# Mixer's batches in a new order, its first norm and constants moved into the expert stage, and products that nobody reads in TensorE's waits

**Profile.** One profiled execution on the slowest core, in us unless ns is written; L12 is line 12 of the kernel. 1 busy time (PEld: TensorE's weight loads), 2 busy tenths in 40 slices (PEclk: granted clock), 3 DMA queues, 4 the chain that ended last, 5 costly groups with the idle time before them and its releaser, 6 DMA issues. The chain is left out here.

```text
span 3210.4 us, 58010 instructions
## 1 busy us (share of the span) xinstructions
PE 3007.8 (94%) x19318; PEld 1851.8 (58%) x19318; DVE 2189.5 (68%) x6661; ACT 1564.2 (49%) x3534; POOL 1207.6 (38%) x1525
## 2 busy tenths in 40 slices
PE   6799999999998995899999999999999968999996
PEld 3566766666665673344444444444444327888886
DVE  6777777777763324678888888888888852445545
ACT  3456556565652112466666666666666631111111
POOL 2123223232234113233444444444443243455554
PEclk8899999999999997899999999999999989999998
DMA  8111010010122981221222222222222207999995
GB/s 290 6 37 60 33 64 33 33 64 33 51 82 98 318 280 35 59 62 56 74 74 77 77 77 77 77 77 77 77 77 73 79 33 215 241 274 273 273 267 159
DMA packets 290912, 354.82 MB, mean 111 GB/s; under 512 B 49855, under 2 KB 240178, under 8 KB 290624
## 3 DMA queue, kind: packets, MB, share of 16 engines
q1 hardware_dynamic: 261632, 313.41, 30.9%
q0 software_dynamic: 28464, 34.71, 5.0%
q10 hardware_dynamic: 544, 3.15, 0.3%
HBM read 234.16 MB, written 122.34 MB: 111 GB/s over the span
## 5 line engine op out<-in xcount | busy, mean ns | idle before, releaser
L2859 DVE TENSOR_REDUCE negmax<-psum 128x1 f32<-128x512 f32 x1024 | 669.3, 684 | 123.0 <-PE psum L3416 117.8
L2476 ACT ACTIVATE pT<-psum 128x512 f32<-128x512 f32 x1024 | 576.8, 600 | 254.9 <-PE psum L3443 221.4
L3416 PE MATMUL psum<-k_stack,q_stack 96*128 96x512 bf16 x1024 | 356.0, 388 | 11.1 <-DVE negmax L2859 8.0
L3443 PE MATMUL psum<-q_stack,k_stack 99*128 99x512 bf16 x1024 | 347.6, 381 | 8.9 <-ACT pT L2476 6.2
L4040 POOL DMA_INDIRECT src_rows<-ye,place x142 | 222.4, 1566 | 283.4 <-DVE ye L4092 221.3
L944 ACT ACTIVATE probs<-probs,negmax 128x256 f32<-128x256 f32 x512 | 252.8, 495 | 124.4 <-DVE negmax L1035 122.7
L4057 ACT ACTIVATE actT_x<-psum 128x512 f32<-128x512 f32 x142 | 84.8, 597 | 440.0 <-PE psum L4182 440.0
L3457 PE MATMUL psum<-pT,v_tile 128*32 128x512 f32 x2048 | 272.5, 604 | 1.6 <-ACT pT L2476 1.0
L4182 PE MATMUL psum<-xT_x,w_x 128*128 128x256 f32 x1136 | 258.2, 381 | 1.2 <-DVE xT_x L4067 1.2
L4194 PE MATMUL psum<-w_x,actT_x 128*128 128x256 f32 x1136 | 256.6, 380 | 0.0
L1035 DVE CUSTOM_DVE_ANT_0 probs<-psum,band_mask 128x256 f32<-128x256 f32 x512 | 181.4, 421 | 104.5 <-PE psum L1308 104.1
(11 more groups left out here) (410 smaller groups left out, 5592.5 us busy)
## 6 DMA issues: line engine op xcount, KB each, us to landing
w_x<-in_L_ffn_w_dram SPq DMA_DIRECT2D x142, 512.0 KB, 5.2
w_e<-in_L_ffn_w_dram SPq DMA_DIRECT2D x46, 1024.0 KB, 6.4
q_stacks<-q_part SPq DMA_DIRECT2D x192, 128.0 KB
q_stack<-q_stacks SPq DMA_DIRECT2D x64, 384.0 KB, 3.7
padded<-w_e SPq DMA_DIRECT2D x32, 650.0 KB, 6.0
xe<-padded SPq DMA_DIRECT2D x71, 260.0 KB, 5.4
gate_rows<-mods SPq DMA_DIRECT2D x66, 256.0 KB, 5.4
src_e<-src_rows SPq DMA_DIRECT2D x30, 512.0 KB, 6.5
```

The costliest lines, as they stand in the source:

```text
L2476: act.activation(pT[:, 4 * (s % 2) + r, :], bank(m, 2 + n % 2), ACT.Exp, scale=float(DHQ) ** -0.5)\
L2859: dve.tensor_reduce(negmax[:, p // REP, h:h + 1], bank(m, max_bank(b, 16 * g + p)), AX.X, ALU.max, negate=True).then_inc(max_read, 1)
L3416: pe.matmul(bank(m, max_bank(b, 16 * g + p)), q_stack[0:K_SCORE, h, t * P:(t + 1) * P], k_stack[0:K_SCORE, g, :], start=True, stop=True).t ...
L3443: pe.matmul(bank(m, 2 + n % 2), k_stack[:, g, kc * P:(kc + 1) * P], q_stack[:, REP * g + r, :], start=True, stop=True).then_inc(sT_done, 1)
```

**Old kernel.**

- time, median of 3: 3214.14 us (3205.98 to 3215.07)
- profiled execution, its own time: 3212.12 us
- profiled execution, span in the trace: 3210.4 us
- TensorE busy: 3007.8 us, 94%
- VectorE / ScalarE / GpSimd busy: 68% / 49% / 38%
- mean granted TensorE clock: 0.971

**Computes.**

```python
x = x + ga * local_attention(modulated_norm(x))          # layer 0
x = x + gb * experts0(modulated_norm(x))                 # routed part: 1,024 tokens, then a bias for every token
x = x + ga * linear_attention(modulated_norm(x))         # layer 1, the mixer
h = modulated_norm(x)
src = rms(h + gqa(h)); src = rms(src + moe(src))         # 8 experts, top 2, capacity 2,560 rows each
x = x + gb * src
```

**Modification.** The mixer, and the block after it, take the batches in the order 2, 3, 4, 0, 1, 5 to 15; batches 2 and 3 have no rows of layer 0's routed experts. The sums for batches 0 and 1 are both made inside the mixer, by VectorE, between its first steps. The weight of a row is now applied in the expert block when the row is copied out of PSUM (`copy_out`; three small VectorE instructions a tile more in `place_rows`). The norm of the mixer's first batch is issued in VectorE's program of the expert block, after the second last tile's `copy_out` and ahead of the last tile's `copy_hidden`. The constants are made by GpSimd between scatters, the waits for them in the mixer go. TensorE gets products that nobody reads (`keep_busy`, 128x512 each): 4 after the last expert tile, 2 ahead of each of the first two `key_values_sum`, 1 in the first `transpose_o1`, and 8 after the mixer's last product.

```diff
+BATCH = (2, 3, 4, 0, 1) + tuple(range(5, B))
...
-                dve.memset(expert_norm[g][:, :, D + 2:D + 4], 0.0)
+                dve.tensor_copy(expert_norm[g][:, :, D + 2:D + 4],
+                                m.route_w0[:, g * (NT * TOPK):(g + 1) * (NT * TOPK)].rearrange("p (t k) -> p t k", k=TOPK))
...
-            for u in range(2):
-                sp.wait_ge(sent[u], 16 * ((NTILE0 + 1 - u) // 2))
-            for j in range(NT // 2):
-                sp.dma_start(got[:, 2 * j:2 * j + 2, :, :].rearrange("p t k d -> p t (k d)"),
-                             chosen_out0[2 * j * P * TOPK:(2 * j + 2) * P * TOPK, :]
-                             .rearrange("(t p k) d -> p t (k d)", p=P, k=TOPK)).then_inc(got_in[j], 16)
...
+            def plain_constants():
+                pool.memset(m.ln_eps[:, :], LN_EPS).then_inc(consts, 1)
+                pool.memset(m.norm_eps[:, :], EPS_NORM).then_inc(consts, 1)
+                pool.memset(m.ones_bf[:, :], 1.0).then_inc(consts, 1)
+                pool.memset(m.load_before[:, :, :], 0.0).then_inc(consts, 1)
+                pool.memset(m.gate_cols[:, :, :], 0.0).then_inc(consts, 1)
+                pool.memset(m.max_part[:, :], 0.0).then_inc(consts, 1)
+                pool.iota(m.expert_i[:, :], [[1, E]], base=0, channel_multiplier=0).then_inc(consts, 1)
+
+                pool.iota(m.token_i[:, :], [[P, 2 * NT]], base=-2 * S, channel_multiplier=1).then_inc(consts, 1)
+                pool.memset(m.v_one[:, :, :, :], 1.0).then_inc(consts, 1)
...
+                if i == 3:
+                    plain_constants()
+                if i == 5:
+                    mask_rows()
+                if i == 7:
+                    mask_columns()
+                if i == NTILE0 - 5:
+                    pool.wait_ge(consts, 10)
+                    pool.wait_ge(m.mixer_w_in, 16 * MIXER_LOADS)
+                    pool.tensor_copy(m.gate_cols[:, :, 0:E], m.gate_w[:, :, :]).then_inc(consts, 1)
...
+                dve.tensor_scalar(ys[:, i % 2, :], bank(m, 4 + i % 2)[:, 0:D], weight[:, i % 2:i % 2 + 1], None,
+                                  ALU.mult).then_inc(y_ready, 1)
...
+                u = slice(i % 2, i % 2 + 1)
+                dve.tensor_tensor(change[:, u], xs[:, i % WB0, D + 3:D + 4], xs[:, i % WB0, D + 2:D + 3], ALU.subtract)\
+                    .then_inc(change_ready, 1)
+                dve.scalar_tensor_tensor(out=second[:, u], in0=xs[:, i % WB0, D + 1:D + 2],
                                          scalar=float(-P * i), in1=m.token0[:, NTL:NTL + 1], op0=ALU.add,
                                          op1=ALU.not_equal).then_inc(second_ready, 1)
                 dve.wait_ge(second_ready, i + 1)
-                dve.tensor_tensor(place[:, i % 2:i % 2 + 1], second[:, i % 2:i % 2 + 1], xs[:, i % WB0, D:D + 1], ALU.add)\
-                    .then_inc(place_ready, 1)
+                dve.wait_ge(change_ready, 2 * i + 1)
+                dve.tensor_tensor(change[:, u], change[:, u], second[:, u], ALU.mult).then_inc(change_ready, 1)
+                dve.wait_ge(change_ready, 2 * i + 2)
+                dve.tensor_tensor(weight[:, u], change[:, u], xs[:, i % WB0, D + 2:D + 3], ALU.add)\
+                    .then_inc(weight_ready, 1)
+                dve.tensor_tensor(place[:, u], second[:, u], xs[:, i % WB0, D:D + 1], ALU.add).then_inc(place_ready, 1)
...
+            def mixer_norm():
+
+                step = Steps(dve, m.norm0_s, (B + NG) * LN_STEPS, LN_STEPS)
+                emit_layernorm(dve, step, m, [m.x[:, (BATCH[0] * NT + t) * D:(BATCH[0] * NT + t + 1) * D] for t in range(NT)],
+                               m.xn0_ready, None, all_rows_read)
+                step.close()
+
+            def all_rows_read():
+                dve.wait_ge(xT_done, NTILE0)
 
             copy_rows(0)
             copy_rows(1)
@@ -1698,17 +1765,10 @@
                 if i + 2 < NTILE0:
                     copy_rows(i + 2)
                 copy_out(i)
-
-            step = Steps(dve, dve_s, 0, 0)
-            dve.wait_ge(rows2_in, 16 * NG)
-            for t in range(NT):
-                dve.wait_ge(got_in[t // 2], 16)
-                dve.wait_ge(first_ready, t + 1)
-                step(dve.scalar_tensor_tensor(out=bank(m, t)[:, 0:D], in0=got[:, t, 1, :],
-                                              scalar=m.route_w0[:, t * TOPK + 1:t * TOPK + 2], in1=bank(m, t)[:, 0:D],
-                                              op0=ALU.mult, op1=ALU.add))
-                step.settle()
-                dve.tensor_tensor(acc[:, t, :], bank(m, t)[:, 0:D], rows2[:, 0, 0, :], ALU.mult).then_inc(gated, 1)
+                if i == 8:
+                    dve.memset(m.k_stack[K_SCORE:K_FULL, :, :], 1.0)
+                if i == NTILE0 - 2:
+                    mixer_norm()
...
+            pe.wait_ge(m.mixer_w_in, 16 * MIXER_LOADS)
+            keep_busy(pe, m, 0, 4)
+
+
+def keep_busy(pe, m, at, n):
+
+
+    for _ in range(n):
+        pe.matmul(bank(m, at), m.ident[:, :], m.wq1[:, :, :].rearrange("p c n -> p (c n)"), start=True, stop=True)
...
+            for g in range(ROWS_MOE0 // S):
+                sp.dma_start(expert_gate[g], mods_dram[0, g, 2:3, :].partition_broadcast(P)).then_inc(got_in[g], 16)
...
+            for u in range(2):
+                sp.wait_ge(m.sent0[u], 16 * ((NTILE0 + 1 - u) // 2))
+            for g in range(ROWS_MOE0 // S):
+                sp.dma_start(got[g].rearrange("p t k d -> p t (k d)"), chosen_out0[g * S * TOPK:(g + 1) * S * TOPK, :]
+                             .rearrange("(t p k) d -> p t (k d)", p=P, k=TOPK)).then_inc(got_in[g], 16)
             for b in range(-3, -1):
...
+            def add_experts(g):
+
+                step = Steps(dve, sum_s, 1 + 6 * g, 6)
+                dve.wait_ge(got_in[g], 32)
+                first, gate = got[g][:, :, 0, :], expert_gate[g]
+                for h in range(2):
+                    half = first[:, 2 * h:2 * h + 2, :]
+                    step(dve.tensor_tensor(half, half, got[g][:, 2 * h:2 * h + 2, 1, :], ALU.add))
                     step.settle()
-                    step(dve.tensor_tensor(acc1[:, t, :], acc1[:, t, :], gate1, ALU.mult))
+                    step(dve.tensor_tensor(half, half, gate.to_broadcast([P, 2, D]), ALU.mult))
                     step.settle()
-                    step(dve.tensor_tensor(x_tile(1, t), x_tile(1, t), acc1[:, t, :], ALU.add))
+                    x_half = halves(m.x[:, g * (NT * D) + h * (2 * D):g * (NT * D) + (h + 1) * (2 * D)])
+                    step(dve.tensor_tensor(x_half, x_half, half, ALU.add))
                 step.settle()
+                step.close()
...
+            def opening():
+                first_stats(1, 1)
+                first_stats(1, 0)
+                first_variance(1)
+                add_experts(0)
+                key_values_sum(0)
+                divide(0, 0)
+                divide(0, 1)
+                divide(0, 2)
+                divide(0, 3)
+                first_newton(1)
+                add_experts(1)
+                gate(0, 0)
+                gate(0, 1)
+                second_stats(0, 0)
+
+            step = Steps(dve, sum_s, 0, 1)
+            dve.tensor_copy(src[:, :, :, D].rearrange("p a t -> p (a t)"), m.token_i[:, :])
+            step(dve.tensor_copy(expert_f[:, :], m.expert_i[:, :]))
+            step.settle()
+            step.close()
+            opening()
...
             def key_values_sum(b):
+                if b < 2:
+                    keep_busy(pe, m, 0, 2)
...
             def transpose_o1(b, j):
                 if j == 0:
+                    if is_first(b):
+                        keep_busy(pe, m, 6, 1)
...
+            keep_busy(pe, m, 3, 8)
```

More of the change, by code:

```diff
@@ L118, in allocate @@
     m.x_third = ctx.enter_context(nc.semaphore("x_third"))
-    m.cols1_in = ctx.enter_context(nc.semaphore("second_columns_in"))
+    m.sent0 = [ctx.enter_context(nc.semaphore(f"expert_rows_sent{u}")) for u in range(2)]
     m.bias1_in = ctx.enter_context(nc.semaphore("second_bias_in"))
@@ L179, in mixer_weights @@
     m.n1w = sb("n1w_rows", [P, D])
+    m.block_mask = sb("block_mask", [P, HPC1, DH1])
+    m.head_mask = sb("head_mask", [P, HPC1])
+    m.before = sb("before", [P, P], BF16)
+    m.ones_bf = sb("ones_bf", [P, P], BF16)
+    m.expert_i = sb("expert_i1", [P, E], I32)
+    m.token_i = sb("token_i", [P, 2 * NT], I32)
+    m.gate_cols = sb("gate_columns", [P, C, VW])
+    m.v_one = sb("v_one", [P, NT, D // HPAIR, HPAIR + 1])
+    m.v_tile = sb("v_tile", [P, 2, NT, HKV, VW])
+    m.k_stack = sb("k_stack", [K_FULL, HKV, S], BF16)
+    m.max_part = sb("max_part", [P, 2 * NMP], BF16)
+    m.load_before = sb("load_before", [P, NT, E], BF16)
+    m.ln_eps = sb("ln_eps", [P, 1])
+    m.norm_eps = sb("norm_eps", [P, 1])
 def loop(nc, eng, start, end):
@@ L553 @@
 LOCAL_LOADS = 10
+MIXER_LOADS = 13 + 4 * C
 def load_x(sp, m, I, b, done):
@@ L1568, in routed_experts_block @@
         ys = sb("ys_e", [P, 2, D])
```

(103 more changed lines are left out.)

97 lines of the change are left out of this document (19 added, 78 removed).

**Forecast.** TensorE, busy 94% of the span, allowed gains only where idle or slow. About 6 us from the entry, 3 plus 1 to 2 from the clock, less 1 to 2: about 9 us saved, 3205 us, range 3193 to 3214.

**Outcome.** New time over old: 0.9975, so close to no change.

| | before | after |
|---|---|---|
| time, median of 20 runs each | 3213.76 us (3205.98 to 3219.06) | 3205.28 us (3201.36 to 3210.82) |
| ratio to before | | 0.9975, 95% interval 0.9969 to 0.9982 |
| span of the profiled execution | 3210.4 us | 3201.2 us (its own time: 3202.91 us) |
| TensorE busy | 3007.8 us | 3019.7 us |
| mean granted TensorE clock | 0.971 | 0.976 |

The change saves 8.5 us, a quarter of a per cent. TensorE's busy time rose by 11.9 us: it includes the products that nobody reads, so a higher busy time beside a shorter span says nothing good or bad here.

A forecast was written before the change was run, and what follows sets the result against it.

The forecast's parts named there:

- The saving at the entry: Between layer 0's experts and the mixer: 10 and 4.9 us saved, 5.5 and 3 back, about 6 us saved.
- the clock in the mixer's opening: Mixer's first products: TensorE's clock high instead of 0.58, about 3 us saved, 1 to 2 more from products further in.
- Load and sum off the path: Mixer entry: load and sum of batch 0 leave TensorE's path, about 10 us saved.
- 4.9 for the norm: Mixer entry: the first norm, 4.9 us, leaves the mixer.
- The norm is not hidden: Last expert tile: norm ahead of `copy_hidden` costs 5.5 us, and its 16 products 3 us more at a lower clock.
- What the opening gives back: Mixer's first steps: bias rows behind two larger loads and VectorE's two sums cost 1 to 2 us.
- The exit: Mixer's exit, TensorE's 13.30 us DMA wait: eight products end within it, the clock falls again; no gain, no loss.
- The strongest way to the other side: Mixer opening: late bias rows and sums delay the pipeline's fill beyond the entry's saving, 3222 us; chance of slower 0.06.

**Why the prediction was right.**

The kernel was forecast at 3205 us and took 3205.28 us, against 3213.76 us before. The forecast gave a change of over 0.3% a chance of 0.48 and one within 0.3% a chance of 0.46; the change was 0.25%. The saving at the entry was understood; one step, the clock in the mixer's opening, failed, and the total fits in part by luck.

**The main cause, shown.** The gain comes from the new batch order with the expert sums deferred. In the old order the mixer's first norm had to wait for the last scatter, the load of batch 0's rows and their weighted sum; batch 2 has no such rows. With the order and the deferred sums alone, the norm and the constants back at the mixer's head and no idle products, the kernel took 3204.21 us. With that kernel set back to the old order, batch 0's rows loaded and added ahead of the norm, it took 3216.11 us, and the mixer's first transposes started 11.1 us later.

**Load and sum off the path: forecast 10 us, right.** The wait of TensorE between its last expert product and the mixer's first transposes fell from 19.97 to 5.21 us. Those 14.8 us are the 10 for load and sum and the 4.9 for the norm that the forecast had.

**The norm is not hidden: right in kind.** It was moved into the expert stage but ahead of the copy that the last tile's products wait for. Forecast was 5.5 us of wait and 3 us of slower products; measured were 5.3 and 1.7 us (5.40 us for the 16 products instead of 3.72). The second term was too large by 1.3 us, because the clock was at half for only part of them, until 1219.3 us. So the norm's move saved nothing. Against the 4.9 us that the norm took in the kernel before, partly on ScalarE, the 7.0 us are a small loss. Against the same norm, all on VectorE, at the mixer's head they are even: with the order alone TensorE idled 12.06 us there instead of 5.21. With the norm placed behind the last tile instead, the kernel took 3201.01 us and the first transposes came 5.4 us earlier, counted from the last tile.

**The clock in the opening: this step failed.** 3 us were forecast from a high clock in the mixer's first products, and 1 to 2 more from the later idle products. The first transposes did run at full clock (1.06 us instead of 1.94). But ScalarE, which copies their result, was busy until 1227.67 us with the 1.28 us load of its function table at the block's start, so TensorE then waited 1.69 us; with the order alone, where the table load lay under the norm, it waited 0.87. Transposes and wait together took 2.75 us at full clock and 2.81 at half. After these waits, 1.8 us at the block's start and 1.7 here, the clock fell again at 1229.5 us, and the eight projections took 5.40 us where they had taken 5.45. The products of keys and values took 3.56 us instead of 2.04, although idle products had run until 3.7 us ahead of them. Without any idle product the kernel took 3206.18 us, the same within its interval. The Trainium skill (TensorE: Matmul & The Clock Gate, HAM oscillation) tells of a kernel in which the wait for a load after each short burst of products put the clock back to half, every time. The trace agrees in part: in the changed kernel between 1200 and 1345 us the clock fell five times, but it stayed at full through waits of 1.48 and 1.52 us between 1279 and 1288 us. Over this whole stretch the granted clock did rise, from 0.80 to 0.87; the gain lay mostly where TensorE had been idle.

**What the opening gives back: forecast 1 to 2 us, measured 2.8 at the second batch and 1.2 at the third.** The lead of 10.4 us at the first transposes was 7.6 us at the second batch's and 9.2 at the third's. Since this net loss stands where the forecast had a net gain of 3 us (4 to 5 from the clock less 1 to 2), the opening was missed by about 4 us. Two causes of the loss can be seen. GpSimd waited 14.93 us for the bias rows, whose load was issued behind two larger ones, and began the query features 2.9 us after ScalarE had them ready; the products of keys and values came 20.42 us behind the first transposes instead of 19.14. Then VectorE's sum for batch 1 met GpSimd's norm of the second batch. With the bias rows loaded first, the distance of 20.42 us was 19.17, and the time, 3206.42 us, was no shorter. With the norm and the constants at the mixer's head and no idle products it was 18.14 us, since the loads issued at the block's start then land under the norm.

**What made the total fit all the same: luck, in part.** The lead was already 2.6 us in the last tiles of layer 0's experts, which was not forecast. Of it 1.2 us were there at that block's first product, behind local attention, where the change only replaces two small VectorE memsets by copies; in the runs with single edits this was between 0.0 and 1.7 us, so it is a difference between executions. Within the block the lead grew by 1.4 us, and by 1.0 to 1.6 us with every edit. In the kernel before one tile waited 1.26 us for its rows by DMA; after the change it did not:

```profile
1068.45 0.44 PE L1720 MATMUL psum<-ident,xn 128*128 128x128 f32 x2 [1.26 <-DMA xn<-sorted_rows]
```

Whether the smaller load at the block's start does that was not tried. So the forecast of 3205 us is a sum of 6 us from the entry and 3 from the opening, where the two traces have 7.8 us from the entry, a loss of 1.2 in the opening and 2.6 from ahead of both. The errors cancelled.

**The exit: no gain, right.** Eight idle products end 3.87 us before the first expert rows are there, the next load brings a further wait of 4.45 us, and the first 16 products take 4.59 instead of 4.68 us.

**The strongest way to the other side**, a pipeline that fills later by more than the entry saves, did not come: at most 3 us of the lead were lost in the opening, and 9.2 us of it stood again at the third batch.

**What to carry to other kernels.**

At a border between two stages, ask first which data the first step of the new stage really needs, and start with a piece of work that has no tail in the old stage: here that took 11 us of load and sum off the path, and needed no faster instruction. Work that is moved forward into the old stage must stand behind the last thing that the old stage's bottleneck waits for; one place too early in VectorE's order and the move gives back all that it takes (7.0 us here). Loads that the new stage issues at its own start are then no longer hidden under that work: with the norm behind the last tile, the first transposes came 5.3 us earlier than with the norm at the mixer's head, the third batch's only 2.2 us. Products that nobody reads raised the busy time and the clock a little, and are worth keeping only if a run without them is slower; here it was not measurably so.

**What the runs showed of the hardware that had not been expected.**

VectorE and GpSimd slowed each other where both ran instructions with two inputs on tiles in SBUF. The timeline of VectorE after the change, in the sum for batch 1, has the same kinds of additions of 128x512 alone (first three rows) and beside GpSimd's norm of the second batch (the others):

```profile
1234.30 0.69 DVE L2765 TENSOR_TENSOR pT<-pT 128x512 f32<-128x512 f32 x1 [5.66 <-DMA pT<-chosen_out]
1235.03 0.69 DVE L2767 TENSOR_TENSOR pT<-pT,resid 128x512 f32<-128x512 f32 x1
1235.75 0.69 DVE L2770 TENSOR_TENSOR x<-x,pT 128x512 f32<-128x512 f32 x1
...
1258.47 1.10 DVE L2765 TENSOR_TENSOR pT<-pT 128x512 f32<-128x512 f32 x1
1259.61 0.98 DVE L2767 TENSOR_TENSOR pT<-pT,resid 128x512 f32<-128x512 f32 x1
1260.63 0.98 DVE L2770 TENSOR_TENSOR x<-x,pT 128x512 f32<-128x512 f32 x1
```

VectorE's additions took 0.98 to 1.10 us instead of 0.69. GpSimd's two steps took 3.93 and 3.00 us, where the kernel before, without such a neighbour, had 2.33 and 2.32. The kernel before already had the effect elsewhere: this is one VectorE addition beside GpSimd's addition of the bias (from 1238.60 to 1241.92 us) and the same behind it:

```profile
1238.70 0.90 DVE L2767 TENSOR_TENSOR oraw<-oraw,resid 128x256 f32<-128x256 f32 x1
...
1243.09 0.43 DVE L2767 TENSOR_TENSOR oraw<-oraw,resid 128x256 f32<-128x256 f32 x1
```

The Trainium skill (SBUF — State Buffer, Who interferes with whom) states that a VectorE instruction with two inputs in SBUF contends with a GpSimd instruction that reads SBUF. The trace agrees in kind, and shows the size here: VectorE's additions of 128x512 took 40 to 60% longer, those of 128x256 about twice as long, and GpSimd's steps up to 70% longer. A sum that is taken off one path and put among others is paid there by two engines.
